# Retention queries, pooled sums and combine offsets moved in a three-stage kernel

### Which function is being tuned?

```python
x = x + xattn(layernorm(x), ctx)          # B=128, T=32, D=256; 257 keys
x = x + attn(layernorm(x))                # retention, below
x = x + ffn(layernorm(x))                 # below

def attn(x, Wq, Wk, Wv):
    Q, K, V = x @ Wq, x @ Wk, x @ Wv
    m = einsum('btd,bt->td', K, V.sum(-1))
    # s = gamma * s + m[t] over t = 1..T-1; S is the stack of s
    return S.reshape(-1, T).T[None] * Q

def ffn(x, W1, b1, W2, b2, Wa, Wb):
    pooled = x.mean(axis=1)
    logits = tanh(pooled @ W1 + b1) @ W2 + b2
    # top 3 of 8 experts for each of the 128 batches, with weights w
    return x + sum_e gelu(x @ Wa[e]) @ Wb[e] * w[:, e]
```

### Which lines change?

Eight chunks stay. The queries are counted in halves k (0 to 15). Halves 0 to 2 are made in the three draining steps of attention, into two banks that held turned context, and ScalarE copies them into the place of the xn2T groups that they read; halves 3 and 4 stand ahead of the state product, half 5 and the first later ones behind it. Halves 0 to 5 are scaled from SBUF, a whole chunk in one instruction, the others from PSUM as before. The pooled sums of chunks 0 to 6 take the normalised rows with a constant mask (pool_mask) one step of the loop later; only chunk 7 keeps its weights and its shift. The experts' combine reads its offsets from the plan in two parts at most (the first eight, then the rest) instead of four, the first part at the head of the tile. Beside the lines shown, names, semaphores and the mask are declared, and pool_w becomes pool_last for one chunk.

```diff
@@ -69,6 +69,21 @@
     if isinstance(count, int) and count <= 0:
         return
     eng.wait_ge(sem, count)
+
+
+NCH = 8
+EARLY = 3
+MADE = 6
+
+
+def half_of(t, k):
+
+    return t[:, :].rearrange("p (j i d) -> p j i d", i=NCH, d=D)[:, 2 * (k % 2):2 * (k % 2) + 2, k // 2, :]
+
+
+def group_of(k, g):
+
+    return (2 * (k % 2) + g) * NCH + k // 2
...
@@ -228,6 +244,10 @@
             m.build_constants(pool)
             m.build_tables(pool)
             pool.memset(m.u_rows[:, :], 0.0).then_inc(m.made, 1)
+            pool.memset(m.pool_mask[:, :], 0.0).then_inc(m.masked, 1)
+            pool.wait_ge(m.masked, 1)
+            pool.tensor_copy(m.pool_mask[:, 0:(NCH - 1) * (T + GB)].rearrange("p (i n) -> p i n", n=T + GB)[:, :, 0:GB],
+                             m.batch_mask[:, :].unsqueeze(1).to_broadcast([P, NCH - 1, GB])).then_inc(m.masked, 1)
             def rstd_of(g, ag, rs, eps_added, var_eps, bn2, rstd, ready):
                 wait_for(pool, ready, g - 1)
@@ -324,10 +344,20 @@
                                                 ident[:, :])
                     last.then_inc(ctx_turned[j], 1)
+            def early(k, g):
+
+                wait_for(pe, early_copied, k - 1)
+                for dc in range(DC):
+                    last = pe.matmul(psC[k % 2][:, g * D:(g + 1) * D], xn2T[:, group_of(k, g) * DC + dc, :],
+                                     m.a_wq[:, dc, :], start=(dc == 0), stop=(dc == DC - 1))
+                if g == 1:
+                    last.then_inc(early_done, 1)
+
             def step(i, r, ahead, front, mid, back, last_one):
                 f, c, b, a = i, i - 1, i - 2, i - 3
                 even, odd = r % 2, (r + 1) % 2
                 rc = (r + NR - 1) % NR
+                drain = i - NG if isinstance(i, int) else -1
                 if isinstance(i, int) and i == 2:
                     retention_weights(i)
                 if mid:
@@ -347,6 +377,8 @@
                     for dc in range(DC):
                         last = turn(pe, psT[:, dc, :], pv[even][:, dc * P:(dc + 1) * P], ident[:, :])
                     last.then_inc(pv_turned, 1)
+                if drain == 1:
+                    early(1, 0)
                 if front:
                     wait_for(pe, pT_ready, c)
                     wait_for(pe, ctx_in[r], (f - r) * (32 // NR) + 32)
@@ -364,6 +396,11 @@
                         last = pe.matmul(psY, pvT[even][:, dc, :], x_wkv[:, dc, D:2 * D], start=(dc == 0),
                                          stop=(dc == DC - 1))
                     last.then_inc(y_done, 1)
+                if drain == 1:
+                    early(1, 1)
+                if drain == 2:
+                    early(2, 0)
+                    early(2, 1)
                 if last_one:
                     wait_for(pe, xn2_ready, a + 1)
                     wait_for(pe, pvT_ready, b + 1 if back else NG)
@@ -379,6 +416,9 @@
                     for h in range(2):
                         last = turn(pe, psP[:, h * P:(h + 1) * P], probs[odd][:, h * P:(h + 1) * P], ident[:, :])
                     last.then_inc(p_turned, 1)
+                if drain == 0:
+                    early(0, 0)
+                    early(0, 1)
                 if front:
                     turn_context(f, r, (2, 3))
                 if front:
@@ -445,6 +485,10 @@
                 if last_one:
                     wait_for(act, xn2_turned, a + 1)
                     copy(xn2T[:, ds(a * DC, DC), :], psT).then_inc(xn2T_ready, 1)
+                if isinstance(i, int) and i >= NG:
+                    k = i - NG
+                    act.wait_ge(early_done, k + 1)
+                    copy(half_of(m.xn2T, k), psC[k % 2].rearrange("p (g d) -> p g d", g=2)).then_inc(early_copied, 1)
                 if front:
                     context_copy(f, even, 2)
...
@@ -726,18 +769,21 @@
             last = pe.matmul(psV[:, dc, :], m.u_rows[:, dc * P:(dc + 1) * P], m.decay[:, :], start=True, stop=True)
         last.then_inc(v_done, 1)
-        def queries(i):
-
-            for h in range(2):
-                wait_for(pe, q_scaled, 2 * i + h - 1)
-                for g in range(2):
-                    at = ((2 * h + g) * NCH + i) * DC
-                    for dc in range(DC):
-                        last = pe.matmul(psR[h][:, g * D:(g + 1) * D], xn2T[:, at + dc, :], m.a_wq[:, dc, :],
-                                         start=(dc == 0), stop=(dc == DC - 1))
-                last.then_inc(r_done, 1)
-
-        queries(0)
+        def queries(k):
+
+            if k - 2 < MADE:
+                wait_for(pe, r_copied, k - 1 - EARLY)
+            else:
+                pe.wait_ge(q_scaled, k - 1)
+            for g in range(2):
+                at = group_of(k, g) * DC
+                for dc in range(DC):
+                    last = pe.matmul(psR[k % 2][:, g * D:(g + 1) * D], xn2T[:, at + dc, :], m.a_wq[:, dc, :],
+                                     start=(dc == 0), stop=(dc == DC - 1))
+            last.then_inc(r_done, 1)
+
+        for k in range(EARLY, MADE - 1):
+            queries(k)
         pe.wait_ge(v_copied, 1)
         for dc in range(DC):
             last = pe.matmul(psM, vT[:, dc, :, :].rearrange("p b t -> p (b t)"), m.a_wk[:, dc, :],
@@ -745,13 +791,23 @@
         last.then_inc(m_done, 1)
         def pool_rows(i):
-            pe.wait_ge(weights_done, i + 1)
+
+            pe.wait_ge(xn_done, C * i + C)
+            if i == 0:
+                pe.wait_ge(m.masked, 2)
+            for j in range(C):
+                pe.matmul(psPool[j * T:(j + 1) * T, :], m.pool_mask[:, i * T:(i + 1) * T], q_c[:, j, i, :],
+                          start=(i == 0), stop=False)
+
+        def pool_last_rows():
+
+            i = NCH - 1
+            pe.wait_ge(weights_done, 1)
             for src, dst, n, ready in ((bn2_c, psShift, 1, shift_done), (x_c, psPool, D, pool_done)):
                 for j in range(C):
-                    last = pe.matmul(dst[j * T:(j + 1) * T, :], pool_c[:, j, i, :], src[:, j, i, 0:n],
-                                     start=(i == 0), stop=(i == NCH - 1))
-                if i == NCH - 1:
-                    last.then_inc(ready, 1)
+                    last = pe.matmul(dst[j * T:(j + 1) * T, :], pool_last[:, j, :], src[:, j, i, 0:n],
+                                     start=(n == 1), stop=True)
+                last.then_inc(ready, 1)
         def turn_rows(i, h):
             k = 2 * i + h
@@ -763,15 +819,18 @@
                     last = turn(pe, psX[k % 2][:, o:o + P], q_c[:, 2 * h + g, i, dc * P:(dc + 1) * P], m.ident[:, :])
             last.then_inc(xn_turned, 1)
-        queries(1)
-        queries(2)
-        for i in range(NCH):
-            if i + 3 < NCH:
-                queries(i + 3)
-            pool_rows(i)
-            if 1 <= i < NCH - 1:
+        for k in range(MADE - 1, MADE + 2):
+            queries(k)
+        for i in range(NCH - 1):
+            if 2 * i + MADE >= MADE + 2 and i + MADE // 2 < NCH:
+                queries(2 * i + MADE)
+                queries(2 * i + MADE + 1)
+            if i >= 1:
+                pool_rows(i - 1)
                 for h in range(2):
                     turn_rows(i - 1, h)
+        pool_rows(NCH - 2)
+        pool_last_rows()
         pe.wait_ge(pool_copied, 1)
...
@@ -824,6 +883,9 @@
             act.activation(xnT_c[:, :, 2 * h:2 * h + 2, i, :],
                            psX[k % 2][:, :].rearrange("p (c g n) -> p c g n", c=DC, g=2), ACT.Copy).then_inc(xn_copied, 1)
+        for k in range(EARLY, MADE):
+            act.wait_ge(r_done, k - EARLY + 1)
+            act.activation(half_of(q_all, k), psR[k % 2].rearrange("p (g d) -> p g d", g=2), ACT.Copy).then_inc(r_copied, 1)
         for i in range(NCH - 1):
             normalise(i)
             if i > 0:
@@ -859,11 +921,16 @@
         dve.wait_ge(s_ready, 1)
         def scale_q(i):
-            s = s_rows[:, :].rearrange("p (q t) -> p t q", q=QS).unsqueeze(1).to_broadcast([P, 2, T, QS])
+            s = lambda n: s_rows[:, :].rearrange("p (q t) -> p t q", q=QS).unsqueeze(1).to_broadcast([P, n, T, QS])
+            if 2 * i < MADE:
+                wait_for(dve, r_copied, 2 * i + 2 - EARLY)
+                q = q_c[:, :, i, :].rearrange("p g (t q) -> p g t q", q=QS)
+                dve.tensor_tensor(q, q, s(C), ALU.mult).then_inc(q_scaled, 2)
+                return
             for h in range(2):
-                dve.wait_ge(r_done, 2 * i + h + 1)
+                dve.wait_ge(r_done, 2 * i + h + 1 - EARLY)
                 dve.tensor_tensor(q_c[:, 2 * h:2 * h + 2, i, :].rearrange("p g (t q) -> p g t q", q=QS),
-                                  psR[h][:, :].rearrange("p (g t q) -> p g t q", g=2, q=QS), s, ALU.mult) \
+                                  psR[h][:, :].rearrange("p (g t q) -> p g t q", g=2, q=QS), s(2), ALU.mult) \
                     .then_inc(q_scaled, 1)
...
@@ -883,11 +950,12 @@
         def weights(i):
             dve.wait_ge(ag_done, i + 1)
```

(47 more changed lines are left out.)

### Where does the old version spend its time?

One profiled execution on the slowest core, in us unless ns is written; L12 is line 12 of the kernel. 1 busy time (PEld: TensorE's weight loads), 2 busy tenths in 40 slices (PEclk: granted clock), 3 DMA queues, 4 the chain that ended last, 5 costly groups with the idle time before them and its releaser, 6 DMA issues.

```text
span 944.3 us, 20238 instructions
## 1 busy us (share of the span) xinstructions
PE 874.8 (93%) x5820; PEld 734.0 (78%) x5820; DVE 588.6 (62%) x1458; ACT 530.4 (56%) x1040; POOL 213.8 (23%) x627
## 2 busy tenths in 40 slices
PE   6799999999667569999999999999999999999995
PEld 4577777777456358888888888888888888899995
DVE  2477777777463565666565656555566676688755
ACT  4365656565113676565665556464666666677750
POOL 3123232322143123212110211222122221033300
PEclk9899999999888879999999999999999999999997
DMA  9855555552031067243434242432223323455574
GB/s 291 264 179 173 180 170 178 172 180 72 1 112 40 28 212 235 90 163 107 136 111 156 91 157 91 133 119 85 90 90 92 110 90 102 140 177 169 176 290 179
DMA packets 90922, 132.83 MB, mean 141 GB/s; under 512 B 3922, under 2 KB 54226, under 8 KB 90322
## 3 DMA queue, kind: packets, MB, share of 16 engines
q1 hardware_dynamic: 90834, 131.81, 42.7%
HBM read 123.41 MB, written 8.39 MB: 140 GB/s over the span
## 4 chain that ended last, share of the span: by engine, by line
PE 66%; DVE 3%; issue 2%; ACT 1%; DVEq 1%; DMA 1%; SPq 0%; ACTq 0%
PE pair L1313 27%; PE pair L1286 27%; PE pair L736 3%; PE pair L1320 3%; PE pair L1295 3%; PE pair L84 2%; DVE bn L876 1%; DMA own_b<-in_L_ffn_Wb_dram 1%; DVEq L1084 1%; DVE xn2T L865 1%; DVE x_rows L1377 1%; PE pair L751 0%; ACT xn2T L818 0%; DVE acc L1214 0%; ACT xnT L824 0%
## 5 line engine op out<-in xcount | busy, mean ns | idle before, releaser
L1249 DVE TENSOR_TENSOR h_lo<-pair,h_hi 128x512 fp32r<-128x512 f32 (+1 forms) x224 | 134.3, 602 | 126.2 <-ACT pair L1182 125.8
L1181 ACT ACTIVATE h_hi<-pair 128x512 fp32r<-128x512 f32 (+1 forms) x224 | 118.4, 528 | 166.6 <-PE pair L1286 166.4
L1092 POOL COPY cols<-xnT 128x64 f32 x368 | 109.9, 351 | 442.7 <-issue 442.7
L1313 PE MATMUL pair<-h_hi,wb_hi 128*128 128x512 f32 (+1 forms) x448 | 161.4, 360 | 2.0 <-DVE h_lo L1249 1.8
L1286 PE MATMUL pair<-x_hi,wa_hi 128*128 128x512 f32 (+1 forms) x448 | 160.2, 358 | 0.0
L1286 PE MATMUL pair<-x_lo,wa_hi 128*128 128x512 f32 (+1 forms) x448 | 159.1, 355 | 0.0
L1313 PE MATMUL pair<-h_lo,wb_hi 128*128 128x512 f32 (+1 forms) x448 | 159.0, 355 | 0.0
L1313 PE MATMUL pair<-h_hi,wb_lo 128*128 128x512 f32 (+1 forms) x448 | 159.0, 355 | 0.0
L1286 PE MATMUL pair<-x_hi,wa_lo 128*128 128x512 f32 (+1 forms) x448 | 159.0, 355 | 0.0
L1214 DVE SCALAR_TENSOR_TENSOR acc<-pair,slot_w,acc 128x64 f32 x408 | 91.7, 277 | 82.4 <-issue 39.6
L1182 ACT ACTIVATE pair<-pair 128x512 f32<-128x512 f32 (+1 forms) x224 | 117.7, 525 | 0.0
(11 more groups left out here) (202 smaller groups left out, 1238.5 us busy)
## 6 DMA issues: line engine op xcount, KB each, us to landing
acc<-in_ctx_dram SPq DMA_DIRECT2D x32, 1024.0 KB
raw_a<-in_L_ffn_Wa_dram SPq DMA_DIRECT2D x56, 512.0 KB, 3.6
raw_b<-in_L_ffn_Wb_dram SPq DMA_DIRECT2D x56, 512.0 KB, 3.8
own_a<-in_L_ffn_Wa_dram SPq DMA_DIRECT2D x16, 512.0 KB, 6.0
own_b<-in_L_ffn_Wb_dram SPq DMA_DIRECT2D x16, 512.0 KB, 7.2
x_all<-in_x_dram SPq DMA_DIRECT2D x8, 512.0 KB, 7.1
xnT<-in_ctx_dram SPq DMA_DIRECT2D x32, 128.0 KB
out_dram<-x_all SPq DMA_DIRECT2D x8, 512.0 KB, 2.9
```

The source lines that it names most:

```text
L1092: last = eng.tensor_copy(dst[:, :, (first + j) * T:(first + j + 1) * T], m.xnT[:, :, ds(v[j], T)])
L1181: act.activation(h_s[fc % 4][0][:, 0:n], hidden, ACT.Gelu_apprx_tanh).then_inc(gelu_done, 1)
L1249: dve.tensor_tensor(lo, psH[fc % 4][:, 0:size(t) * T], hi.bitcast(F32), ALU.subtract).then_inc(h_lo, 1)
L1313: last = pe.matmul(psZ[r][dc][:, 0:n], wb_s[q][a][:, fc, dc * P:(dc + 1) * P], h_s[fc % 4][b][:, 0:n], start=(fc == 0 and k == 0), stop=(f ...
```

### What were the times without the change?

| | |
|---|---|
| median of 3 runs | 945.73 us (945.67 to 946.16) |
| the profiled execution: its own time, span | 946.02 us, 944.3 us |
| TensorE busy | 874.8 us, 93% |
| VectorE busy | 588.6 us, 62% |
| ScalarE busy | 530.4 us, 56% |
| GpSimd busy | 213.8 us, 23% |
| mean granted clock of TensorE | 0.969 |

### What was expected?

The prediction took a TensorE-VectorE loop of 9.74 us per chunk as the bound between attention and experts. Sum: 945.7 - 19.5 + 2.0 + 1.8 + 0.5 - 1.9 = 928.6 us, range 922.5 to 935.5.

### Did it help?

Run time went down by 2.5%.

The changed kernel takes 922.03 us (median of 4 runs, 919.77 to 923.14) beside 945.70 us for the kernel before (4 runs): ratio 0.9754, 95% interval 0.9726 to 0.9782, or 23.7 us less. The profiled execution took 919.77 us, the fastest of the four, with a span of 917.6 us.

A forecast was written before the change was run, and what follows sets the result against it.

The forecast's parts named there:

- The size of a chunk: Between attention and experts: without the wait for weights, a chunk costs TensorE's own work, 0.70 + 1.90 + 4.26, about 7 us.
- a better clock: In the denser stretch between attention and the experts: could bring 3 us more, left outside the sum.
- The state matrix: After attention: stands behind half-chunks worth about 3.2 us, not a full chunk of 6.38; some 3 us earlier.
- The early queries: Three of eight chunks' queries made earlier, three halves in attention's drain where TensorE idles; part of the 19.5 us.
- waits: Between attention and experts: TensorE no longer waits about 2.9 us per pass for VectorE's weights; 8 of the 19.5 us.
- work moved: Work taken out of the stretch before the last queries' end: the rest of 19.5 us after 3 and 8.
- The longer way from the last normalised chunk ahead of the router: Two sets of pooled sums (0.70 each) and the pooled and turned mean come before the router: about 2.0 us lost.
- The delay of attention's draining steps by the early queries: In attention's drain: the query halves made there delay its chain by about 1.8 us.
- The mask: At the start: the constant mask costs perhaps 0.5 us.
- The offsets: Experts bound by TensorE, so loading ahead gains nothing there; behind the last tile VectorE's loads shrink by about 1.9 us.
- The rival of the prediction: Offsets at tile heads delay VectorE's low part, 0.6 us in each of 28 wide tiles; middle gives 15: 948; slower 0.03.

### Why the time fell further than predicted

**Main cause.** TensorE takes its work in program order, and before the change it stopped in every chunk for weights that VectorE made only after scaling the queries TensorE had just finished. With the pooled sums alone moved a chunk later (from normalised rows, with a mask) the kernel took 928.4 us instead of 945.6, and with nothing but their place moved, from the same rows and weights, 930.4 us. The order is what counts, 15.1 of the 23.7 us; what the other source adds (2 us between the two medians) lies within the intervals.

**The size of a chunk: the step that failed.** The prediction took TensorE's work per chunk (pooled sums, turns, queries), 0.70 + 1.90 + 4.26, about 7 us, as the new pass and put the end of the last queries 19.5 us earlier. These are durations of a stretch with a mean granted clock of 0.81 to 0.82, between its two levels (1.2 and 2.4 GHz), with TensorE pausing 3 us in each pass. In the changed kernel's two full passes without a pause (273.73 to 283.93 us) the clock is 1.00, and they take 0.57 + 1.02 + 3.46 = 5.05 us. Nearly all of the difference is the clock: turns and queries are the same instructions, and with the pooled sums as they were and only moved, a pass has 0.63 + 1.02 + 3.47 = 5.12 us of work. Measured from the state product, the last queries end 37.4 us on (246.55 to 283.93) instead of 60.2 (247.79 to 307.98): 22.8 us less, 3.3 more than forecast; two passes shorter by 1.8 us each would be 3.6, an estimate. The prediction did name a better clock, as a possible 3 us beside the sum; it left it out of the sum. Five idle matmuls in each of five chunks of the kernel before, put where TensorE waited, raised the clock to 1.00 and took 4.8 us off (940.8 beside 945.6), which shows the clock's part by itself. The Trainium skill says in "TensorE: Matmul & The Clock Gate", Part 1, that the default state is the throttled one and that activity releases it; this case agrees, 0.81 without the added matmuls and 1.00 with them.

**The state matrix.** It came 3.3 us sooner (8.77 us from the state product to the state rows before, 5.50 after), as forecast, but not for the reason given. The prediction said that it stood behind half-chunks worth 3.2 us instead of a full chunk of 6.38. Two halves are a full chunk: x16 instructions in both kernels. They took 3.54 us because the clock was 1.00 instead of 0.62, as TensorE had been fed while attention drained: it was busy for 10.07 of the 12.5 us ahead, instead of 7.22 of 13.8. With the early queries alone they took 3.54 us too; with the moved sums alone, where attention's end is as before, 6.03.

**The early queries.** The prediction counted part of its 19.5 us to them. Alone they took off 3.1 us (942.5 beside 945.6): the freed time of TensorE turned into waiting for weights, 22.4 us instead of 17.3. In the changed kernel, beside the moved sums, the stretch from the state product to the first wide tile is 4.2 us shorter (82.0) than with the moved sums alone (86.2), 2.9 of it by the earlier state (5.50 us instead of 8.43). The moved sums alone had made the stretch 16.3 us shorter (86.2 instead of 102.5). The prediction split its 19.5 us into some 3 for the state, 8 for waits and the rest, 8.5, for work moved: too little for the waits and the clock that comes with them, too much for the work moved.

**What is given back.** The longer way from the last normalised chunk ahead of the router was put at 2.0 us: 3.6 us (296.3 to 299.9) instead of 1.9, so 1.7. The delay of attention's draining steps by the early queries was put at 1.8: these three steps took 14.50 us (232.05 to 246.55) instead of 13.75 (234.04 to 247.79), so 0.75, since the queries lie in TensorE's waits there. The mask was put at 0.5 us; added to the kernel before, with nothing using it, it gave 945.2 beside 945.5 us, so no run shows such a cost.

**The offsets: the other step that failed.** The prediction said that the tiles are bound by TensorE, so that loading the combine's offsets ahead, in two parts instead of four, brings nothing there, and 1.9 us behind the last tile. With that change alone the kernel took 939.5 us instead of 945.6, 6.1 us less by the medians (4.2 to 8.9 by the ratio's interval). The profile shows 1.7 us behind the last tile, as forecast; 1.4 in the last stage, whose turns start at full clock behind the shorter pause (1.00 over the first 3 us instead of 0.50; 7.48 us of TensorE instead of 10.06); and 1.8 in the tiles of eight slots, where VectorE made TensorE wait twice per tile for 0.2 to 0.3 us. The other 1.2 us of the medians' 6.1 are not located. The rival of the prediction, that loading at the head of a tile would hold up VectorE's low part by 0.6 us in each of 28 tiles, did not come: the tiles take 572.6 us instead of 574.4. One wait for a low part stays, of 1.8 us, near the first tiles of eight slots; before, TensorE waited as long around there, in three pieces, and whether the loads have a part in it is not shown.

**The sum.** The parts alone gave 17.2 + 3.1 + 6.1 = 26.4 us, the whole 23.7; with intervals 3 to 11 us wide they can't be told from additive. In the profiles, from state product to first wide tile 20.5 us fell away and behind it 4.9, against 17.5 (19.5 less 2.0) and 1.9 forecast. The state product came 1.2 us sooner, where the drain and the mask had been forecast to put it 2.3 us later; the cause of that 1.2 is open. The profiles themselves differ by 26.7 us, as the changed kernel's is of its fastest run.

### What carries over to other kernels?

When a wait is taken out of TensorE's order, the durations in the old profile are those of its old clock: look at the granted clock of the stretch, and cost the new pass with rows of the same instruction at the full level as well. In an engine that works in program order, first try moving the consumer one step later, before changing what it consumes. Work moved ahead of a serial loop brings little while each pass still waits for the same partner: three of eight chunks' queries made earlier gave 3.1 us here.

### What did the runs show of the hardware that was not expected?

A pause of TensorE costs twice: idle matmuls in it made the kernel 4.8 us faster, and shortening the pause ahead of the last stage from 3.4 to 1.7 us saved another 1.4 us behind it, with the clock at 1.00 instead of 0.50 over the stage's first 3 us. Over all profiles the saving is 0.6 to 1.6 us, as the stage behind the longer pause took 15.4 to 16.4 us.

GpSimd's addition of a chunk took 3.96 us in the one case where VectorE was multiplying two SBUF tensors beside it, and 2.35 to 2.37 elsewhere. The kernel with the early queries alone has the same 3.96 us at the same place; with the moved sums alone, where VectorE multiplies PSUM by an SBUF tensor, all five additions take 2.36 to 2.37. The timeline of the changed kernel (start, length, engine, what):

```profile
255.29 3.75 DVE L928 TENSOR_TENSOR xn2T<-xn2T,s_rows 128x1024 f32<-128x1024 f32 x2
...
257.30 3.96 POOL L753 TENSOR_TENSOR x_all<-x_all,xn2T 128x1024 f32<-128x1024 f32 x1 [10.09 <-DVE xn2T L928]
...
262.56 2.35 POOL L753 TENSOR_TENSOR x_all<-x_all,xn2T 128x1024 f32<-128x1024 f32 x1
```

The Trainium skill, "GPSIMD Engine Reference", section 1, lists GpSimd's SBUF interfaces as shared with VectorE, with contention from instructions that have two SBUF inputs; this row agrees. That the overlap alone made the difference was not tried by itself.
